# Two lower parts moved within VectorE's slot, and the last group ended by pairs of tiles

## The diff under test

In VectorE's slot the lower part of chunk 0 moves from behind `spread_y` to behind `row_sums`, and the lower part of chunk 7 stands behind one tile's dot products instead of two. In the last group TensorE makes the outputs of the last two chunks for tiles 0 and 1 first and then for tiles 2 and 3; the statistics, scales and normalization go by the same pairs; beta2 is added to the residual beforehand by GpSimd; VectorE multiplies by g2 and adds the result; each pair has a store of its own.

```diff
@@ TensorE: after the last slot's chunks
+                def output_end(U, s):
+                    l, g = layer_group(s)
+                    for h, ts in enumerate(PAIRS):
+                        for c in range(CF - BEHIND, CF):
+                            r = (CF * s + c) % HRING
+                            pe.wait_ge(s_split, CF * U + c + 1)
+                            for t in ts:
+                                for p, (a, w) in enumerate(((hid_hi, w2_hi), (hid_hi, w2_lo), (hid_lo, w2_hi))):
+                                    mm = pe.matmul(FF[h][:, (t % 2) * D:(t % 2 + 1) * D], a[:, r, t * P:(t + 1) * P],
+                                                   w[:, l, c, :], start=False, stop=(c == CF - 1 and p == 2), skip_group_check=True)
+                        mm.then_inc(s_ff, 1)
...
@@ ScalarE: after
-                    norm_y(U, (SLOTS - 1) % 2, range(TG))
+                    for h, ts in enumerate(PAIRS):
+                        act.wait_ge(e_nm, h + 1)
+                        for t in ts:
+                            act.activation(y_tok[:, par, t, :], y_tok[:, par, t, :], ACT.Identity, bias=nm_f[:, t:t + 1],
+                                           scale=rs_f[:, t:t + 1]).then_inc(e_yn, 1)
...
@@ GpSimd: after
                     finish(LAPS - 1, SLOTS - 2)
-                    scale_y(U)
-                    post(LAPS - 1, SLOTS - 1)
-                    finish(LAPS - 1, SLOTS - 1)
+                    g = QG - 1
+                    pool.wait_ge(s_res[g % 2], 16 * (LAPS * QG // 2))
+                    for h in HALF:
+                        pool.tensor_tensor(x_fin[:, g % 2, h], x_fin[:, g % 2, h],
+                                           beta2_row[:, L - 1].unsqueeze(1).broadcast_to([P, TG // 2, D]),
+                                           ALU.add).then_inc(e_res, 1)
+                    at_least(pool, s_yn, TG * U)
+                    for h, half in enumerate(HALF):
+                        pool.wait_ge(e_ve, h + 1)
+                        pool.tensor_tensor(rs_f[:, half], ve_f[:, half], minus_half[:, half], ALU.pow).then_inc(e_rs, 1)
+                        pool.wait_ge(e_rs, h + 1)
+                        pool.tensor_tensor(nm_f[:, half], ng_f[:, half], rs_f[:, half], ALU.mult).then_inc(e_nm, 1)
...
@@ VectorE: every slot
                         if nxt:
                             row_sums(U + 1)
+                        low(U, s, 0)
                         if s > 0:
                             stats_y(U - 1, s - 1)
...
                             spread_y(U - 1)
-                        low(U, s, 0)
                         low(U, s, 1)
...
                         if nxt3:
-                            dots_of(i, s + 3, range(0, 2))
+                            dots_of(i, s + 3, range(0, 1))
                         low(U, s, 7)
                         if nxt3:
-                            dots_of(i, s + 3, range(2, 4))
+                            dots_of(i, s + 3, range(1, 4))
                             diagonal(i, s + 3)
...
@@ VectorE: after
-                    take_y(LAPS - 1, SLOTS - 1)
-                    stats_y(U, SLOTS - 1)
-                    spread_y(U)
+                    for h, ts in enumerate(PAIRS):
+                        pair = slice(ts[0], ts[-1] + 1)
+                        dve.wait_ge(s_ff, CF * U + CF - 1 + h)
+                        for t in ts:
+                            dve.tensor_tensor(y[:, t, :], FF[h][:, (t % 2) * D:(t % 2 + 1) * D], n_tok[:, s % 2, t, :],
+                                              ALU.add).then_inc(e_y, 1)
...
+                    dve.wait_ge(e_res, 2)
+                    for h, ts in enumerate(PAIRS):
+                        for t in ts:
+                            dve.wait_ge(e_yn, t + 1)
+                            dve.tensor_tensor(y[:, t, :], y[:, t, :], g2_row[:, L - 1, :], ALU.mult).then_inc(e_sc, 1)
+                        for t in ts:
+                            dve.wait_ge(e_sc, t + 1)
+                            dve.tensor_tensor(x_fin[:, g % 2, t, :], x_fin[:, g % 2, t, :], y[:, t, :], ALU.add).then_inc(e_out, 1)
```

More of the change, by code:

```diff
@@ L617, in graph_net @@
             s_b, s_g2, s_c1 = sem("bias_rows_loaded"), sem("g2_rows_loaded"), sem("c1_row_made")
+            e_y, e_st, e_mv, e_ve = sem("end_sum"), sem("end_stats"), sem("end_mean_var"), sem("end_var_eps")
+            e_rs, e_nm, e_yn, e_sc = sem("end_rstd"), sem("end_shift"), sem("end_norm"), sem("end_scaled")
+            e_res, e_out = sem("end_res_plus_beta2"), sem("end_out_ready")
+            PAIRS = (range(0, TG // 2), range(TG // 2, TG))
+            END = LAPS * SLOTS - 1
             b2_row = y_tok[:, 0, 0:L, :]
@@ L713, in after @@
                 def after(U):
-                    for g in range(QG - 2, QG):
-                        put_out(LAPS - 1, g, False)
+                    put_out(LAPS - 1, QG - 2, False)
+                    g = QG - 1
+                    for h, ts in enumerate(PAIRS):
+                        pair = slice(ts[0], ts[-1] + 1)
+                        sp.wait_ge(e_out, ts[-1] + 1)
+                        sp.dma_start(out_v[:, bass.ts(NG - 1, TG), :][:, pair], x_fin[:, g % 2, pair]).then_inc(s_out[g % 2], 16)
+                    sp.wait_ge(s_out[g % 2], 16 * (LAPS * QG // 2 + 1))
                 first_sync(sp, tail)
@@ L837, in some @@
                                 turn_n(U + 1, s + 1)
-                        for c in range(CF - BEHIND, CF):
-                            output(U, s, c)
+                        if U == END:
+                            output_end(U, s)
+                        else:
+                            for c in range(CF - BEHIND, CF):
+                                output(U, s, c)
                 first_tensor(pe, tail)
@@ L918, in after @@
                 def after(U):
-                    norm_y(U, (SLOTS - 1) % 2, range(TG))
+                    par = (SLOTS - 1) % 2
+                    for h, ts in enumerate(PAIRS):
[3 more added lines that the diff above has]
+                                           scale=rs_f[:, t:t + 1]).then_inc(e_yn, 1)
                 first_scalar(act, tail)
@@ L1238, in after @@
-                    spread_y(U)
+                    s, g = SLOTS - 1, QG - 1
+                    y = y_tok[:, s % 2]
+                    dve.wait_ge(s_base, 4 * U + 4)
+                    dve.wait_ge(s_x, 4 * U + 4)
+                    dve.wait_ge(s_fin, 2 * (LAPS * QG))
+                    at_least(dve, s_nmf, U)
+                    for h, ts in enumerate(PAIRS):
+                        pair = slice(ts[0], ts[-1] + 1)
+                        dve.wait_ge(s_ff, CF * U + CF - 1 + h)
[3 more added lines that the diff above has]
+                        for t in ts:
+                            dve.wait_ge(e_y, t + 1)
+                            dve.bn_stats(st_f[:, t, :], y[:, t, :]).then_inc(e_st, 1)
+                        for t in ts:
+                            dve.wait_ge(e_st, t + 1)
+                            dve.bn_aggr(mv_f[:, t, :], st_f[:, t, :]).then_inc(e_mv, 1)
+                        dve.wait_ge(e_mv, ts[-1] + 1)
+                        dve.tensor_scalar(ng_f[:, pair].unsqueeze(2), mv_f[:, pair, 0:1], -1.0, None, ALU.mult)
+                        dve.tensor_scalar(ve_f[:, pair].unsqueeze(2), mv_f[:, pair, 1:2], EPS, None, ALU.add).then_inc(e_ve, 1)
```

## What the kernel has to compute

```python
def layernorm(x, gamma, beta):
    mu = jnp.mean(x, axis=-1, keepdims=True)
    var = jnp.var(x, axis=-1, keepdims=True)
    return (x - mu) * jax.lax.rsqrt(var + EPS) * gamma + beta
...
for l in range(attn_w.shape[0]):
    si = x @ attn_w[l, :d]
    sj = x @ attn_w[l, d:]
    scores = si[:, :, None] + sj[:, None, :] + attn_b[l]
    scores = jnp.where(scores >= 0, scores, 0.2 * scores)
    scores = jnp.where(mask, scores, -jnp.inf)
    attn = jax.nn.softmax(scores, axis=-1)
    agg = jnp.einsum('bij,bjd->bid', attn, x)
    h = layernorm(x + agg, g1[l], beta1[l])
    ff = jax.nn.gelu(h @ W1[l] + b1[l], approximate=False) @ W2[l] + b2[l]
    x = layernorm(h + ff, g2[l], beta2[l])
```

## Where the time went without the edit

| what | value |
|---|---|
| time, median of 3 (lowest, highest) | 1562.35 us (1561.89, 1564.15) |
| the profiled execution: its time, its span | 1562.23 us, 1560.4 us |
| busy share of the span: TensorE, VectorE, ScalarE, GpSimd | 96%, 88%, 71%, 58% |
| TensorE's granted clock from 1000 to 1022.9 us | 1.00 of full speed |
| weight loads of `output` held by the lower part (L1018) | 36.3 us in 93 waits |
| end of the upper part (L854) of chunk 7, of chunk 0, in the slot shown below | 1002.43 us, 1008.76 us |
| row sums of the next slot (L1113) there | start 1008.19 us, 0.41 us long |
| VectorE's idle time in a slot there, waiting for ScalarE | 1.00, 1.12 and 0.27 us |
| the end: ScalarE normalizes four tiles (L859) | start 1547.58 us, 2.07 us long |
| the end: GpSimd's three passes over the group (L937, L941, L951) | 2.48 us each |

### Profiler output for the unedited kernel

One profiled execution on the slowest core, in us unless ns is written; L12 is line 12 of the kernel. 1 busy time (PEld: TensorE's weight loads), 2 busy tenths in 40 slices (PEclk: granted clock), 3 DMA queues, 4 the chain that ended last, 5 costly groups with the idle time before them and its releaser, 6 DMA issues. The chain is left out here.

```text
span 1560.4 us, 35206 instructions
## 1 busy us (share of the span) xinstructions
PE 1502.3 (96%) x11360; PEld 1268.8 (81%) x11360; DVE 1370.5 (88%) x4305; ACT 1100.7 (71%) x1948; POOL 901.0 (58%) x1008
## 2 busy tenths in 40 slices
PE   5899999899999999999999999999999999999995
PEld 3677776788888888888888888888888888888884
DVE  6999999798988899988889999989899999898952
ACT  5788888366767676767676767776767676767663
POOL 5799998335455465645454657363637573645465
PEclk9999999599999999999999999999999999999998
DMA  6533443500000121200011212000112120000001
GB/s 195 165 132 123 133 134 118 176 8 14 8 14 25 31 69 41 62 15 11 12 31 26 75 35 68 8 14 8 32 28 72 37 67 8 14 8 14 8 28 54
DMA packets 70874, 82.79 MB, mean 53 GB/s; under 512 B 29264, under 2 KB 54096, under 8 KB 70736
## 3 DMA queue, kind: packets, MB, share of 16 engines
q1 hardware_dynamic: 69104, 74.76, 16.6%
q0 software_dynamic: 816, 3.15, 0.6%
q10 hardware_dynamic: 816, 3.15, 0.5%
HBM read 38.95 MB, written 25.17 MB: 41 GB/s over the span
## 5 line engine op out<-in xcount | busy, mean ns | idle before, releaser
L849 ACT ACTIVATE bank<-bank,b_col 128x512 f32<-128x512 f32 x384 | 252.9, 659 | 337.2 <-PE bank L763 337.0
L775 PE MATMUL bank<-w_hi,hid_hi 128*128 128x256 f32 x1536 | 442.6, 288 | 12.8 <-DVE hid_lo L1018 12.5
L775 PE MATMUL bank<-w_lo,hid_hi 128*128 128x256 f32 x1536 | 433.9, 283 | 0.0
L775 PE MATMUL bank<-w_hi,hid_lo 128*128 128x256 f32 x1536 | 433.7, 282 | 0.0
L1018 DVE TENSOR_TENSOR hid_lo<-bank,hid_hi 128x512 fp32r<-128x512 f32 x384 | 259.0, 685 | 101.8 <-ACT hid_hi L854 97.1
L775 PEld LDWEIGHTS bank<-w_hi,hid_hi 128*128 128x128 f32 x1536 | 292.2, 190 | 46.7 <-DVE hid_lo L1018 36.3
L763 PE MATMUL bank<-nT_hi,w_hi 128*128 128x512 f32 x768 | 317.0, 413 | 1.2 <-DVE nT_lo L1147 1.2
L763 PE MATMUL bank<-nT_lo,w_hi 128*128 128x512 f32 x768 | 303.2, 395 | 0.0
L763 PE MATMUL bank<-nT_hi,w_lo 128*128 128x512 f32 x768 | 301.7, 393 | 0.0
L775 PEld LDWEIGHTS bank<-w_lo,hid_hi 128*128 128x128 f32 x1536 | 292.8, 191 | 9.6
L775 PEld LDWEIGHTS bank<-w_hi,hid_lo 128*128 128x128 f32 x1536 | 292.8, 191 | 0.0
(11 more groups left out here) (127 smaller groups left out, 3100.8 us busy)
## 6 DMA issues: line engine op xcount, KB each, us to landing
raw_weights<-xin SPq DMA_DIRECT2D x96, 128.0 KB, 2.3
xin<-in_x_dram SPq DMA_DIRECT2D x16, 512.0 KB, 4.0
first_block_out<-x_res SPq DMA_DIRECT2D x16, 512.0 KB, 2.7
second_block_in<-x_act SPq DMA_DIRECT2D x16, 512.0 KB, 3.8
xin<-second_block_in SPq DMA_DIRECT2D x16, 512.0 KB, 3.9
x_fin<-first_block_out SPq DMA_DIRECT2D x16, 512.0 KB, 4.1
out_dram<-x_fin SPq DMA_DIRECT2D x16, 512.0 KB, 2.9
xh_other<-xh SPq DMA_DIRECT2D x128, 33.0 KB, 2.3
```

The lines of the kernel that those rows point to most:

```text
L775: mm = pe.matmul(FF[t // 2][:, (t % 2) * D:(t % 2 + 1) * D], a[:, r, t * P:(t + 1) * P], w[:, l, c, :], start=(c == 0 and t % 2 == 0 and p ...
L849: act.activation(h[:], h[:], ACT.Gelu, bias=b1_col[:, l, c:c + 1]).then_inc(s_gelu, 1)
```

## Measured

New time over old: 0.982, so faster.

The changed kernel takes 1535.03 us (median of 4 runs, 1532.98 to 1535.96), against 1563.03 us before in the same comparison: 28 us less, a ratio of 0.982 with a 95% interval of 0.9808 to 0.9831, so the gain is clear of the noise and just under 2%. The profiled execution took 1535.7 us, its span is 1533.5 us (1560.4 before).

What follows compares the result with a forecast made beforehand. The prediction took TensorE to bound the second part, with two waits a slot for VectorE's lower parts. 1562.35 - 39 (slots) - 8 (end) = 1515 us, set at 1516 for gaps returning in part; range 1507 to 1530.

Steps and rivals of the forecast that it cites:

- 0.47 + 0.38 = 0.85 us a slot: TensorE's gaps at chunk 7 and chunk 0, waiting for VectorE's lower parts, restarts included; closing both saves 39 us over 46 slots.
- idles some 2.4 us a slot, so it doesn't become the bound: VectorE in each slot: claimed to have 2.4 us of idle time, so that it would not become the bound.
- VectorE's work is only permuted: VectorE's slot: the change was claimed only to reorder its work.
- The two terms: TensorE's gaps in each slot: 0.47 us ahead of chunk 7 and 0.38 ahead of chunk 0, both expected to close.
- The later statistics of y: VectorE makes them 0.6 us later; ScalarE starts its y tiles later but ends them about when chunk 3 is ready.
- The feared new gap ahead of chunk 3: Late y tiles delay chunk 3's GELU; a TensorE gap over 1.2 us a slot gives about 1570 us; slower had 0.03.
- The end: Last group, from taking y to the span's end: pairs and VectorE passes replacing three GpSimd passes save 8 us.

## Review

### Why the prediction was wrong

The prediction was 1516 us, from 1507 to 1530; measured are 1535.03. It gave 0.95 to a gain of over 2%, and the gain is 1.8%: 28 us less, where its sum had 47. The direction held, and so did the mechanism in the ordinary slots (TensorE waits for two lower parts that VectorE makes too late in its order). The size did not.

**What made the kernel faster.** Two things that add up. With both lower parts moved in VectorE's order, TensorE waits hardly or not at all at chunk 7 and at chunk 0, and an ordinary slot falls from 25.71 to between 25.12 and 25.25 us: with the two moves and the old end the kernel took 1544.33 us, 19 to 20 us less. The new end, by pairs of tiles and with VectorE in GpSimd's place, shortens the stretch from the last lower part to the end of the span from 20.8 to 11.7 us. No run parts the pairs from the change of engine.

**The step that failed: "0.47 + 0.38 = 0.85 us a slot", over some 46 slots, 39 us.** The first term is the gap ahead of chunk 7 with the restart behind it. It was right for the ordinary slots: 0.37 us late and 0.10 for the restart. The second, the same at chunk 0, measures 0.02 + 0.10 = 0.12 us in an ordinary slot. The 0.38 was read from one slot, and that slot is one of only 3 of 48 in which TensorE starts more than 0.12 us late at chunk 0. Its length betrayed it, 25.95 us where most take 25.71. Over 32 ordinary slots (44 run steadily, 12 of them with the extra work told below) this put about 8 us too much into the sum. Another 2 us stayed out because every second ordinary slot keeps 0.12 us at chunk 7.

**A second step failed, and cost more: that VectorE "idles some 2.4 us a slot, so it doesn't become the bound".** That was the ordinary slot's number. In 12 slots VectorE makes an adjacency mask as well, 2.2 us more, and waited for ScalarE only 0.31 us in such a slot before. These slots took 25.80 us before and after: the sum had 12 x 0.85 = 10 us for them, and they gave nothing, as VectorE has no pause left in them. With the mask's two passes left out from the second lap on they fell to 25.12 to 25.31 us, and the kernel to 1527.61 us. The two steps make 20 of the 21 us by which the 39 miss the 17.8 us that the traces show ahead of the end.

**"VectorE's work is only permuted" is not quite so.** The same dot products took 240.4 us in place of 228.1, as they ran for longer beside GpSimd's pass that adds the row beta1 + b2. In a slot with a mask the first two took 1.38 and 1.39 us, against 0.98 and 1.39 before, and that uses up the 0.31 us of pause. With GpSimd's pass left out these two took 0.42 us each, every slot behind the first three took 25.12 us, and the kernel took 1524.03 us. So in the 12 slots VectorE's round of 25.8 us is its own work and the time in which it is held.

**The two terms were added as if each stood by itself, and they don't.** In the ordinary slot before, chunk 0's lower part comes just in time, since TensorE is already late by its wait at chunk 7. With only chunk 7's lower part moved (and the new end), TensorE arrived at chunk 0 earlier than VectorE did, it waited 0.49 us there, and the slots stayed at 25.71 us (1553.71 us in all, the new end's gain and hardly more). With only chunk 0's moved, slots grew to 25.85 us and ate up what the new end gave (1562.44 us). The change moves both, so this error cost the forecast nothing; the 0.46 to 0.59 us a slot come only from the pair.

**The later statistics of y** were priced right, as harmless: in the slots ScalarE waited 35.2 us in all for the scales (not at all before), but its waits for the hidden products fell from 337.0 to 281.7 us, and the ordinary slots still reached 25.12 us. The feared new gap ahead of chunk 3 didn't come. With chunk 0's part moved alone the slots got 0.14 us longer; the trace shows GpSimd's pass starting later, under more of the dot products, but no run takes that apart.

**The end** was forecast at 8 us and measured at 9.1 in the traces and 9.3 between the two timed kernels. Taking y starts 1.1 us earlier (1.4 forecast), and two short VectorE passes a tile replace three GpSimd passes of 2.48 us.

### What to carry to other kernels

Before a gap is multiplied by the number of rounds, count in how many rounds it stands; compare the sampled round's length with the usual one, and take a sample of each kind of round. Where a work order has several deadlines to one engine, closing the first wait moves the next one up: look at the slack of every later hand-over, as single moves can give nothing where the pair gives all. An engine's slack is that of its fullest round, with the time in which others hold it.

### What the runs showed of the hardware

VectorE's dot products, with two inputs in SBUF, were held to the end of a whole GpSimd instruction, not slowed in proportion. A dot product of 0.42 us took 1.4 us beside a GpSimd pass over SBUF whose instructions take about 1.4 us each, and ended 0.2 to 0.3 us behind the instruction. One that started with 1.1 us of it still to run took 1.38 us, one that started with 0.6 us to run took 0.89. With the pass left out a dot product took 0.42. The lower part's subtraction, with one operand in PSUM, took 0.68 to 0.69 us either way. The Trainium skill, page "SBUF — State Buffer", section "SBUF: two separate sides", says that a VectorE operation with two SBUF inputs and a GpSimd operation that reads SBUF share a port pair by an exclusive lock for the whole instruction, so that the later one fully blocks. The durations here agree.

TensorE paid 0.10 us for each restart behind a wait: the second matmul of `output` followed the first after 0.22 in place of 0.12 us, even where the wait itself was 0.02 us and showed as no idle time at all.

GpSimd's power of -0.5 took 1.02 us for 4 columns, and 0.71 and 0.96 us for 2. Two halves cost 1.67 us in place of 1.02, so pairs have to win that back by overlap.
